# Edge softmax in chunks of 15, 15, 14 and 12 gathered slots, with the expert activations in another order around them

**Profile.** How to read it: one execution, slowest core, us unless ns; L and a number is a source line. 1 busy time by engine, 2 the same in 40 slices (tenths; PEclk the granted TensorE clock), 3 DMA queues, 4 the chain that set the end, 5 groups by cost and what they waited for, 6 DMA issues and landing times.

```text
span 630.5 us, 7524 instructions
## 1 busy us (share of the span) xinstructions
PE 503.2 (80%) x2759; PEld 330.8 (52%) x2759; DVE 505.1 (80%) x816; ACT 295.2 (47%) x487; POOL 268.9 (43%) x179
## 2 busy tenths in 40 slices
PE   2897899997998989797889898799999969933200
PEld 2256789886887884336444344356445546722200
DVE  4999986796389741686787998999999795399997
ACT  1442410434233326966847867767767223522210
POOL 5151000000000000263486979879889537777103
PEclk9797656989599997986698999999999985555555
DMA  7410000000000001401163565555645101111000
GB/s 199 115 39 1 1 1 3 1 11 1 1 1 8 10 13 35 150 17 34 67 231 115 193 204 190 202 187 197 215 171 205 61 14 10 8 7 9 2 1 33
DMA packets 28439, 46.70 MB, mean 74 GB/s; under 512 B 16016, under 2 KB 18352, under 8 KB 28080
## 3 DMA queue, kind: packets, MB, share of 16 engines
q1 hardware_dynamic: 26608, 45.63, 22.3%
q0 software_dynamic: 1792, 0.58, 1.6%
HBM read 44.42 MB, written 1.77 MB: 73 GB/s over the span
## 4 chain that ended last, share of the span: by engine, by line
DVE 44%; PE 39%; ACT 7%; issue 5%; POOL 3%; DMA 1%; DVEq 0%; SPq 0%; POOLq 0%; ACTq 0%
DVE arena L1666 11%; PE ps L695 8%; PE ps L887 6%; DVE arena L1463 3%; POOL arena L568 3%; PE ps L744 3%; DVE ps L1654 3%; PE ps L717 3%; DVE arena L1852 3%; DVE g L1854 2%; PE ps L1000 2%; PE ps L680 2%; PE ps L861 2%; PE ps L1013 2%; PE ps L833 2%
## 5 line engine op out<-in xcount | busy, mean ns | idle before, releaser
L1666 DVE TENSOR_TENSOR_SCAN arena<-arena,ps 128x1024 f32<-128x1024 f32 x64 | 143.5, 2276 | 20.9 <-ACT arena L1192 12.5
L568 POOL TENSOR_TENSOR arena<-arena 128x1024 f32<-128x1024 f32 x48 | 113.1, 2362 | 36.4 <-DVE arena L1666 22.6
L887 PE MATMUL ps<-arena,ident 128*128 128x512 f32 x256 | 123.8, 607 | 0.5
L1192 ACT ACTIVATE arena<-arena,neg_a 128x1020 f32<-128x1020 f32 x64 | 72.7, 1142 | 46.6 <-DVE arena L1666 44.3
L695 PE MATMUL ps<-arena 128*128 128x64 f32 x576 | 80.8, 310 | 3.1 <-DVE x_tok L1380 3.1
L695 PEld LDWEIGHTS ps<-arena 128*128 128x128 f32 x576 | 80.1, 227 | 3.7 <-issue 2.2
L573 POOL MEMSET arena<- 64x24 f32 (+1 forms) x2 | 0.3, 128 | 180.9 <-PE ps L709 180.8
L887 PEld LDWEIGHTS ps<-arena,ident 128*128 128x128 f32 x256 | 47.2, 194 | 42.6 <-issue 33.7
L624 POOL DMA_INDIRECT arena<-node_rows,src_idx x56 | 55.5, 991 | 31.3 <-issue 16.8
L1177 ACT ACTIVATE arena<-arena,b_col 128x128 f32<-128x128 f32 x192 | 58.3, 386 | 0.0
L1074 ACT ACTIVATE arena<-ps 128x768 f32<-128x768 f32 x48 | 37.5, 809 | 41.0 <-PE ps L744 41.0
(11 more groups left out here) (353 smaller groups left out, 802.5 us busy)
## 6 DMA issues: line engine op xcount, KB each, us to landing
arena<-state_rows SPq DMA_DIRECT2D x56, 512.0 KB, 4.2
cs<-state_rows SPq DMA_DIRECT2D x16, 512.0 KB, 4.3
arena<-dram_edges SPq DMA_DIRECT2D x2, 1024.0 KB, 8.7
arena<-dram_x SPq DMA_DIRECT2D x2, 512.0 KB, 4.6
arena<-node_rows,src_idx POOLq DMA_INDIRECT x56, 2.6
x_tok<-dram_x SPq DMA_DIRECT2D x1, 512.0 KB, 11.0
res_scratch<-x_tok SPq DMA_DIRECT2D x4, 128.0 KB, 2.0
arena<-res_scratch SPq DMA_DIRECT2D x1, 512.0 KB, 3.3
```

What stands on the lines that cost most here:

```text
L568: g.tensor_tensor(gg[n % 2], hh[n % 2], cs[n % GROUP], ALU.mult).then_inc(s["g_ready"], 1)
L887: m = pe.matmul(ps[:, 4 + q, :], ident[:], gg[n % 2][:, 512 * q:512 * q + 512], start=False, stop=True, skip_group_check=True)
L1192: f(da[n % 2].rearrange("p (b s) -> p b s", s=SEQ)[:, :, lo:lo + SEQ - 1], dtv[d][:, c0:c0 + HALF].rearrange("p (b s) -> p b s", s=SEQ)[:, ...
L1666: v.tensor_tensor_scan(o, x0, x1, 0.0, ALU.mult, ALU.add).then_inc(s["scan_ready"], 1)
```

**Timings so far.**

| | us |
|---|---|
| median of 3 runs (lowest to highest) | 631.53 (628.2 to 635.41) |
| profiled execution, its own time | 632.27 |
| its span in the profile | 630.5 |
| TensorE / VectorE / ScalarE / GpSimd busy over the span | 503.2 / 505.1 / 295.2 / 268.9 |
| VectorE idle before the four L1845, from 535 us on | 10.2, released by ScalarE L1249 |

**Task.**

```python
h = (x_flat @ W_gat).reshape(M, HEADS, NUM_EXPERTS)          # 4 heads, 4 experts
e = leaky_relu(a_src[src] + a_dst[dst], negative_slope=0.2)
e_max = segment_max(e, dst); ee = exp(e - e_max[dst])
denom = segment_sum(ee, dst)
agg = segment_sum(h[src] * (ee / (denom[dst] + 1e-16)), dst) + b_gat
scores = layernorm(agg, ln_gamma, ln_beta).reshape(M, HEADS, NUM_EXPERTS).mean(1)
topk_s, topk_i = top_k(scores, 2); w = softmax(topk_s)
for ei in range(NUM_EXPERTS):
    g = where(topk_i == ei, w, 0.0).sum(-1)
    hh = gelu(x @ W1[ei] + b1[ei], approximate=False)
    out = out + g[..., None] * (hh @ W2[ei] + b2[ei])
```

**Patch.** The chunks become 15, 15, 14 and 12 slots in place of four of 14. On ScalarE only Gelu 2 stays between the nodes' own exponentials and those of the first chunk; Gelus 3 and 4 (with the copy of the first half's results) follow the exponentials of chunk 0, Gelus 5 and 6 those of chunk 1, and Gelu 7 those of chunk 2. Buffers sized by the largest chunk grow by one slot.

```diff
-W_AT = (0, 14, 28, 42, W)
+W_AT = (0, 15, 30, 44, W)
+HIDDEN_AFTER = ((3, 4), (5, 6), (7,), ())
 ...
-EARLY, MIDDLE = 2, 5
+EARLY, MIDDLE = 2, 3
 ...
                 f(g1[:], g1[:], ACT.Exp).then_inc(s["exp_ready"], 1)
                 e_w = chunk_weights(W_AT[c + 1] - W_AT[c])
                 f(chunk_exp(W_AT[c + 1] - W_AT[c]), e_w, ACT.Exp).then_inc(s["exp_ready"], 1)
-                if MIDDLE + c < 2 * EXP:
-                    hidden(MIDDLE + c)
+                for n in HIDDEN_AFTER[c]:
+                    hidden(n)
```

**Outcome.** The edit saved 1.0% of the run time.

Over 20 runs of each kernel in turn, the median went from 630.74 us (627.07 to 636.07) to 625.80 us (620.38 to 631.67). The ratio is 0.9896, with a 95% interval of 0.9865 to 0.9928. A later comparison on one chip, 12 runs of the changed kernel against 35 of the one before, gave 625.13 against 629.07 us, ratio 0.9918 (0.9874 to 0.9963). The medians take in every run; the ratios leave out each run over 1.5% above its kernel's fastest, which in the first comparison were five of the changed kernel's and none of the other's, so that the difference of medians, 4.9 us, is the fairer figure there.

A forecast was written before the change was run, and what follows sets the result against it. VectorE carries the chain, and with the late Gelus moved the gathers limit it. The last chunk ends at 603.05 in place of 608.69 us, the rest unchanged: 5.6 us less, so 625.8 us, 8 times in 10 between 622.0 and 629.5.

The forecast's parts named there:

- moving those Gelus would take this wait away: At chunk 0, with only Gelu 2 in between, over at 530.5 us, ScalarE waits for VectorE instead; sums start near 541.3, before 548.64.
- the gathers as the limit: At chunk 0 the gathers limit: with 15 slots VectorE begins about 1.25 us later, at 533.95 us.
- VectorE would wait 1.8 us at the second chunk and 0.5 us at the third: Chunk 0 ends near 551.6 and the 30th gather lands near 553.4; chunk 1 ends near 571.1, the 44th lands near 571.65.
- The moved Gelus had room: On ScalarE, Gelus 3, 4 and the copy end about 551.5, before chunk 1's weights at 559.6; Gelus 5, 6 near 566.5, before 577.4.
- The forecast gain in the last part: The last chunk ends at 603.05 us in place of 608.69, what follows is unchanged: 5.6 us less.
- The 44th gather: Last gather of chunk 2, issued at 569.21 us and landing near 571.65.
- let VectorE begin 2.44 us after its issue: Delay from a chunk's last gather to VectorE's start, as measured for the 14th gather, issued at 530.27 us.
- The last chunk: VectorE's final chunk: 16.76 us before, of which some 14.7 scale with the slots; with 12 slots it takes 14.65.
- The way to a slower kernel that was named: Gathers slow under VectorE's earlier work, 1.44 us for 0.94; chunk 2 some 14 us later, kernel near 639 us; slower chance 0.04.

**Why the prediction was right, and where its sum was off.**

The forecast was 625.8 us, within 622.0 to 629.5; the measured median is 625.80 us, from 630.74. It gave a chance of 0.43 to faster by over 1% and 0.53 to a change within 1%; the ratio of 0.9896 (0.9865 to 0.9928) straddles that bound, and the later 0.9918 lies on the other side of it, so the times do not decide between the two.

**The cause.** Before, ScalarE went through Gelus 3 and 4 and the copy of the first experts' results, each waiting for TensorE, ahead of the exponentials of the first chunk. VectorE had the weights of chunk 0 ready 25.1 us after the first gather and stood idle for 9.25 us. The forecast said that moving those Gelus would take this wait away and leave the gathers as the limit. Both came: ScalarE is now ready before the weights are, and three of the four chunks start when their gathers have landed. The stretch from the first gather to the end of the sums fell from 95.28 to 91.38 us, and in a repeated run 91.30 us. This 3.9 us is what the change is shown to be worth. The medians differ by 4.9 us over 20 runs of each kernel and by 3.9 in a second comparison; whether the first figure holds another microsecond from ahead of the first gather stays open.

**The order is the enabling part; the sizes pay only with it.** With the new order and four chunks of 14 the stretch was 93.20 us; with the new sizes and the old order 95.07 us; with both 91.38. While ScalarE held the first chunk up, VectorE had the same 56 slots to do behind it, however they were cut. Once the gathers set the pace, what counts is the work behind the last gather that VectorE still waits for. With four chunks of 14 that is the 56th: issued 73.05 us after the first, 3.38 us to its chunk, 16.77 us for the chunk, 93.20 in all. With the new sizes it is the 44th: issued at 56.57 us, 3.19 us to its chunk, then 16.76 us for 14 slots and 14.86 for the last 12, 91.38 in all.

**The new limit is the gathers.** It was forecast that VectorE would wait 1.8 us at the second chunk and 0.5 us at the third; it waited 2.20 and 1.49 us. Leaving out a quarter of the gathers, with the rest of the work kept, took 6.3 us from the changed kernel and nothing (95.30 against 95.28 us) from the kernel before.

**The moved Gelus had room.** ScalarE waited 8.34 us for VectorE at the first chunk; even with Gelu 3 put back in front it was 2.46 us early and the stretch stayed at 91.25 us. With Gelu 4 and the copy back in front too, it was 95.07. So what had cost the time was Gelu 4 with the copy.

**What was mis-sized.** The forecast gain in the last part was 5.6 us, an end of the sums at 603.05 - 513.41 = 89.64 us after the first gather; it measured 91.38, a gain of 3.9. The missing 1.74 us are in three terms. The 44th gather was taken to be issued 55.80 us after the first, as before, and was issued at 56.57, because the gathers up to it were stretched by more in sum: 0.77 us (0.37 in the repeated run). It was taken to let VectorE begin 2.44 us after its issue, as the 14th had done, and took 3.19: 0.75 us. The last chunk took 14.86 us, not 14.65: 0.21 us, since less of a chunk scales with its slots than was taken (in a kernel with five chunks, 12 slots took 14.87 us and 9 took 12.07, so 0.93 us a slot and a fixed 3.7 us). The way to a slower kernel that was named, gathers slowed by VectorE's earlier work, did happen, at 0.8 us by the 44th gather (0.4 in the repeated run) and not at 14 us.

**A part of the close hit is luck.** The starting point, the median of three runs, was 631.53 us, and 20 runs gave 630.74; from there the 3.9 us of the last part lead to 626.8, not 625.8. Set against the medians, the forecast started 0.8 us too high and took 0.8 us too much off, and the two cancelled. Single runs of one kernel spread over 9 to 14 us, and in the profiles that scatter lies ahead of the last part: the first gather fell anywhere between 508.2 and 516.9 us in ten profiles. The 8.9 us between the first two profiled spans were 3.9 us of this change and 5.0 of that scatter, with the granted TensorE clock at 0.72 before and 0.84 after of full speed over the first 100 us; that the clock caused it is not shown.

**What to carry to other kernels.**

An engine that runs in program order delays the urgent short operation behind every slow producer that the long ones ahead of it wait for; find the moment when the urgent input is ready, and put ahead of it only what is ready by then. When such a wait goes, ask which stream was hidden behind it and size the portions for that stream: the cost that remains is what stands behind the last piece that is still waited for. Where the start of a stage scatters by more than the effect, as here by 9 us against 4, measure the stage from its own first instruction, which here repeated to 0.1 us.

**What was not expected of the hardware.**

A gather of 128 rows was issued every 1.25 us (0.94 busy and 0.30 between), but some took longer, up to 1.84 us. In the ten profiles 70 gathers apart from the first took over 1.0 us. Of these 55 began while VectorE was in an operation with two inputs in SBUF, over 256 to 960 columns, and 11 while it was in the copy of the chunk's rows (L1835), which has one; each of the 66 ended 0.82 us after that operation, within 0.03 us. The other four, at 1.03 and 1.04 us, began together with such an operation, as did a few that took 0.94 us. The gathers that began well inside an operation with an input in PSUM, or inside a reduction, took 0.94 or 0.95 us. With one input of the leaky step moved from SBUF to PSUM, the gather beginning in it took 0.94 us and the one in the next such operation 1.59 us.

This fits what the Trainium skill states in "GPSIMD Engine Reference", section "Specifications": GpSimd shares its SBUF interfaces with VectorE, with contention when a VectorE instruction has two SBUF inputs or runs in a 2-port mode. Whether the copy runs in such a mode no run here shows.

The cost depends on where the starts happen to fall. As the sum of the excess over 0.94 us it was 2.7 us over the 56 gathers of the kernel before, 4.5 and 3.1 us in the two profiles of the changed kernel, and 2.3 us with five chunks. The time from the issue of a chunk's last gather to VectorE's start was not constant either: from 2.3 to 3.7 us where VectorE waited for it, in the runs with all gathers.
